# Moving the first block's weight sums: five of the up product's ten made in place during the first convolution, five spaced over the first down product, and the down product's unit steps interleaved

**Profiler page.** How to read it: one execution, slowest core, us unless ns; L and a number is a source line. 1 busy time by engine, 2 the same in 40 slices (tenths; PEclk the granted TensorE clock), 3 DMA queues, 4 the chain that set the end, 5 groups by cost and what they waited for, 6 DMA issues and landing times. The chain is left out here.

```text
span 2146.0 us, 32027 instructions
## 1 busy us (share of the span) xinstructions
PE 1847.1 (86%) x13512; PEld 1242.5 (58%) x13514; DVE 1270.7 (59%) x2144; ACT 693.3 (32%) x818; POOL 273.2 (13%) x207
## 2 busy tenths in 40 slices
PE   6647972747599999999999999999999999999992
PEld 3425861323287558855784578557855686568640
DVE  7564876544378446844694459545865486547504
ACT  5333554221135213522352225322442234214301
POOL 0021000000002110210021103110221021111201
PEclk9667996878799999999999999999999999999996
DMA  9553657656677646765576567665776476646642
GB/s 263 200 139 113 242 210 254 221 161 206 209 247 241 206 167 238 234 207 200 206 235 210 187 231 249 207 196 188 245 245 187 170 262 226 196 176 227 229 183 68
DMA packets 129457, 444.48 MB, mean 207 GB/s; under 512 B 15714, under 2 KB 48546, under 8 KB 102050
## 3 DMA queue, kind: packets, MB, share of 16 engines
q1 hardware_dynamic: 107650, 394.20, 53.3%
q10 hardware_dynamic: 21664, 48.24, 9.1%
HBM read 386.53 MB, written 55.87 MB: 206 GB/s over the span
## 5 line engine op out<-in xcount | busy, mean ns | idle before, releaser
L1431 PE MATMUL banks<-arena 128*128 128x512 f16 x3360 | 770.7, 387 | 59.7 <-DMA arena<-weight_stream 32.1
L1399 PE MATMUL banks<-arena 128*128 128x256 f16 x5880 | 649.6, 273 | 18.2 <-DVE arena L1613 17.8
L1399 PEld LDWEIGHTS banks<-arena 128*128 128x128 f16 x5880 | 572.6, 98 | 92.6 <-DVE arena L1613 15.2
L1431 PEld LDWEIGHTS banks<-arena 128*128 128x128 f16 x3360 | 326.9, 100 | 438.0 <-issue 55.6
L963 POOL TENSOR_TENSOR arena<-arena 128x256 f32<-128x256 f32 x128 | 137.3, 1103 | 689.1 <-DMA arena<-in_x 689.1
L1726 DVE TENSOR_TENSOR arena<-banks,arena 128x512 f32<-128x512 f32 x80 | 55.2, 691 | 280.8 <-PE banks L1431 280.8
L1302 PE MATMUL wide_bank<-arena 128*128 128x512 f16 (+7 forms) x1344 | 178.1, 290 | 23.8 <-ACT arena L1005 22.4
L1657 DVE TENSOR_TENSOR arena<-arena 128x768 f16<-128x768 f32 (+1 forms) x160 | 185.1, 1198 | 15.1 <-ACT arena L1154 8.3
L1613 DVE TENSOR_TENSOR arena<-banks,arena 128x512 f32<-128x512 f32 x175 | 120.7, 689 | 97.3 <-PE banks L1399 91.1
L1302 PEld LDWEIGHTS wide_bank<-arena 128*128 128x128 f16 x1344 | 119.4, 99 | 94.7 <-ACT arena L1005 23.4
L942 POOL TENSOR_TENSOR arena<-arena 128x512 f16<-128x512 f32 (+1 forms) x34 | 54.7, 1612 | 765.7 <-ACT arena L1045 375.4
(11 more groups left out here) (218 smaller groups left out, 1630.6 us busy)
## 6 DMA issues: line engine op xcount, KB each, us to landing
arena<-weight_stream SPq DMA_DIRECT2D x210, 1280.0 KB, 6.2
arena<-k_padded ACTq DMA_DIRECT2D x62, 512.0 KB, 6.3
arena<-in_x SPq DMA_DIRECT2D x68, 256.0 KB, 4.8
arena<-in_L_ffn_up_w SPq DMA_DIRECT2D x32, 512.0 KB, 7.4
arena<-in_L_ffn_down_w SPq DMA_DIRECT2D x16, 1024.0 KB, 6.7
out<-arena SPq DMA_DIRECT2D x64, 256.0 KB, 3.5
arena<-in_x ACTq DMA_DIRECT2D x60, 256.0 KB, 7.4
weight_stream<-arena SPq DMA_DIRECT2D x30, 512.0 KB, 3.1
```

What stands on the lines that cost most here:

```text
L1399: ins = pe.matmul(o, wt[:, a, k, :], ops[:, A_OP[i], m, k, :], start=(i < 3 and k == j == 0), stop=(k == 3 and j == 2), skip_group_check=True)
L1431: ins = pe.matmul(o, hops[:, u, A_OP[i], a, g * P:g * P + P], wt[:, m, :], start=(i < 3 and u == n == 0), stop=(u == UNITS - 1 and n == 2) ...
```

**Starting point.**

- median of 3 runs: 2145.43 us (2142.93 to 2153.06)
- profiled execution: 2147.82 us, span 2146.0 us
- PE busy: 1847.1 us (86%)
- DVE busy: 1270.7 us (59%)
- ACT busy: 693.3 us (32%)
- POOL busy: 273.2 us (13%)
- DMA: 444.48 MB, mean 207 GB/s
- DVE subtractions of 128x512 f32 (line 1477): 114, mean 692 ns

**Reference program.**

```python
k = K(log_dt, C, log_A_real, A_imag, 1024)            # 64 kernels of 1024
hid = (irfft(rfft(u*mask) * rfft(k))[..., :L] + u*mask*D) * mask   # causal convolution
w  = sum(top_k(hid @ gate_w, 2))                      # routing weight, 8 experts
shared = relu(hid @ up_w)**2 @ down_w                 # 1024 -> 2048 -> 1024
routed = (((hid @ fc1_w) @ expert_w) * w) @ fc2_w     # 1024 -> 512 -> 512 -> 1024
out = x + layernorm(shared + routed, ln_gamma, ln_beta)
```

**Change tried.**

- Up's sums of units 0 to 4 are made in place from the raw weights in SBUF during the first convolution, staged in down's four-block stage. Units 5 to 9 are loaded again (`load_late`) and made at steps 6, 11, 16, 21 and 26 of the first down product's 28. Before, the ten were made at steps 1 to 23, each loaded again, two of them from a DRAM copy that start-up wrote; the copy is gone.
- The first convolution's steps are reordered: the energy, norm and square of pair t-1 now run during the convolution of pair t, and the end of the norm's small chain is made once for four pairs.
- During the first up product, down's units are taken in twos: both plain splits first, the sums of one overlapped with the splits and stores of the other.

```diff
@@ startup, sync @@
-            sp.wait_ge(ring_free, 16)
-            sp.dma_start(w1_dram.ap(), w1_raw.rearrange("p w h k m -> p w (h k m)")).then_inc(w1_out, 16)
...
-            sp.wait_ge(w1_out, 16)
@@ main @@
-        sum_raw = arena.view(GB, F32, 4, 512)
-        sum_four = arena.view(RING, F16, 4, 2, 512)
+        late_raw = arena.view(GB, F32, 4, 512)
+        late_four = arena.view(RING, F16, 4, 2, 512)
...
+        EARLY = 5
...
-        FIRST = ((("down", 0), ("split", 5), ("down", 1), ("split", 6)), (("down", 2), ("split", 7), ("down", 3), ("split", 8)),
-                 (("down", 4), ("split", 9), ("down", 5)), (("down", 6), ("down", 7)), (("down", 8), ("down", 9)))
-        def sum_step(h):
-            for u in range(UNITS):
-                if h == 1 + 5 * u // 2:
-                    return u
-            return None
+        def sum_raw(u):
+            return split_raw(u) if u < EARLY else late_raw
+        def sum_stage(u):
+            return down_four if u < EARLY else late_four
+        def four_stage(d):
+            return late_four if d == UNITS - 1 else down_four
+        def late_unit(h):
+            return EARLY + (h - 6) // 5 if h >= 6 and (h - 6) % 5 == 0 and h <= 26 else None
+        LATE_LOADS = {17: 5, 20: 6, 22: 7, 24: 8, 27: 9}
@@ sync @@
-            for u in range(5):
+            for u in range(EARLY):
                 store_split(u)
+                if u:
+                    store_sum(u - 1)
...
+            def down_pair(a, splits):
+                store_three(a)
+                store_three(a + 1)
+                store_four(a)
+                if a + 2 < UNITS:
+                    load_down(a + 2)
...
+                store_four(a + 1)
+                if a + 2 < UNITS:
+                    load_down(a + 3)
...
-            load_sum(0)
             for gi in range(17, GROUPS):
                 load_weights(0, gi)
-                if gi < 17 + UNITS:
-                    u = gi - 17
-                    store_sum(u)
-                    if u + 1 < UNITS:
-                        load_sum(u + 1)
+                if gi in LATE_LOADS:
+                    u = LATE_LOADS[gi]
+                    if u > EARLY:
+                        store_sum(u - 1)
+                    load_late(u)
@@ scalar, vector: the first down product @@
-                    if B == 0 and sum_step(h) is not None:
-                        sum_high(sum_step(h))
+                    if B == 0 and late_unit(h - 1) is not None:
+                        sum_high(late_unit(h - 1))
...
-                    if B == 0 and h and sum_step(h - 1) is not None:
-                        sum_low(sum_step(h - 1))
-                    if B == 0 and sum_step(h) is not None:
-                        sum_diffs(sum_step(h))
+                    if B == 0 and late_unit(h - 1) is not None:
+                        sum_low(late_unit(h - 1))
+                    if B == 0 and late_unit(h) is not None:
+                        sum_diffs(late_unit(h))
@@ tensor: the first convolution @@
                 convolve(t, 0)
+                if t:
+                    energy(t - 1)
                 convolve(t, 1)
...
-                energy(t)
+            energy(3)
@@ vector: the first convolution, then down's units @@
-            scale_x(1)
             split_low(0)
+            sum_diffs(0)
+            scale_x(1)
             for t in range(4):
                 if t < 3:
                     x_low(t + 1)
                 mask_hid(t, 0)
+                if t:
+                    norm_hid(t - 1)
+                    norm_eps(t - 1)
+                sum_low(t)
                 mask_hid(t, 1)
                 if t < 2:
                     scale_x(t + 2)
                 split_low(t + 1)
-                norm_hid(t)
-                norm_eps(t)
+                sum_diffs(t + 1)
+            norm_hid(3)
+            norm_eps(3)
+            sum_low(4)
...
+            def down_pair(a, splits):
+                three_low(a)
+                four_diffs(a)
+                if a:
+                    hop_low(0, a // 2 - 1, 1)
+                three_low(a + 1)
+                four_low(a)
+                if a == 0:
+                    route_weights(0)
+                for u in splits[:1]:
+                    split_low(u)
+                four_diffs(a + 1)
+                four_low(a + 1)
+                for u in splits[1:]:
+                    split_low(u)
```

More of the change, by code:

```diff
@@ L135, in build @@
     wst = nc.dram_tensor("weight_stream", (P, 2 * PRODUCTS * UNITS, L), F16)
-    w1_dram = nc.dram_tensor("routed_weights", (P, 2, 2 * L), F32)
     with ExitStack() as top:
@@ L148, in build, with startup @@
             amax=sb("amax", [P, 2], F32), slab_in=[top.enter_context(nc.semaphore(f"slab_in{k}")) for k in range(2)])
-        startup(nc, arena, k_dram, w1_dram, x, itok, log_dt, C, log_A_real, A_imag, D, gate_w, up_w, down_w, fc1_w, fc2_w,
+        startup(nc, arena, k_dram, x, itok, log_dt, C, log_A_real, A_imag, D, gate_w, up_w, down_w, fc1_w, fc2_w,
                 expert_w, **keep)
-        main(nc, arena, k_dram, wst, w1_dram, x, up_w, down_w, fc2_w, ln_gamma, ln_beta, out, **keep)
-def startup(nc, arena, k_dram, w1_dram, x, itok, log_dt, C, log_A_real, A_imag, D, gate_w, up_w, down_w, fc1_w, fc2_w, expert_w,
+        main(nc, arena, k_dram, wst, x, up_w, down_w, fc2_w, ln_gamma, ln_beta, out, **keep)
+def startup(nc, arena, k_dram, x, itok, log_dt, C, log_A_real, A_imag, D, gate_w, up_w, down_w, fc1_w, fc2_w, expert_w,
             x_mask, mask, id16, ones16, ones32, gate, pair_scale, scales, rho, tau, amax, slab_in):
@@ L238, in startup @@
         sums_in, sums_out, k_scaled, k_split, k_out = map(sem, ("sums_in", "sums_out", "k_scaled", "k_split", "k_out"))
-        decay_asked, grams, w1_out = sem("decay_asked"), sem("grams"), sem("w1_out")
+        decay_asked, grams = sem("decay_asked"), sem("grams")
         gate_scaled, gate_hi = sem("gate_scaled"), sem("gate_hi")
@@ L628, in _, with main @@
             link(dve.tensor_tensor(s_theta, s_up, s_c, ALU.mult))
-def main(nc, arena, k_dram, wst, w1_dram, x, up_w, down_w, fc2_w, ln_gamma, ln_beta, out,
+def main(nc, arena, k_dram, wst, x, up_w, down_w, fc2_w, ln_gamma, ln_beta, out,
          x_mask, mask, id16, ones16, ones32, gate, pair_scale, scales, rho, tau, amax, slab_in):
@@ L667, in main @@
         down_four = arena.view(GB, F16, 4, 2, 512)
-        sum_raw = arena.view(GB, F32, 4, 512)
-        sum_four = arena.view(RING, F16, 4, 2, 512)
+        late_raw = arena.view(GB, F32, 4, 512)
+        late_four = arena.view(RING, F16, 4, 2, 512)
         theta = sb("theta", [P, PAIRS], F32)
-        nu, nu_diag, nu_col = sb("nu", [P, P], F32), sb("nu_diag", [P, P], BF16), sb("nu_col", [P, 1], F32)
+        nu, nu_diag, nu_col = sb("nu", [P, P], F32), sb("nu_diag", [P, P], BF16), sb("nu_col", [P, 4], F32)
         tmp = sb("tmp", [P, 1], F32)
@@ L782, in splits_for_hops, with sums_for_hops @@
             return (1, 5, 7, 9, 10)[p]
-        FIRST = ((("down", 0), ("split", 5), ("down", 1), ("split", 6)), (("down", 2), ("split", 7), ("down", 3), ("split", 8)),
-                 (("down", 4), ("split", 9), ("down", 5)), (("down", 6), ("down", 7)), (("down", 8), ("down", 9)))
-        def sum_step(h):
-            for u in range(UNITS):
-                if h == 1 + 5 * u // 2:
-                    return u
-            return None
+        def sums_for_hops(p):
+            return (1, 5, 5, 5, 5)[p]
+        def sum_raw(u):
[7 more added lines that the diff above has]
+        LATE_LOADS = {17: 5, 20: 6, 22: 7, 24: 8, 27: 9}
         @block.sync
@@ L812, in load_down, with store_three @@
                              src.rearrange("(c p) m -> p c m", p=P)[:, c:c + far + 1:far, :]).then_inc(raw_in[d % 2], 16)
-            def store_down(d):
+            def store_three(d):
                 at = 70 + d
@@ L819, in store_down, with store_four, load_late @@
                 sp.dma_start(wst.ap()[:, at + 30:at + 51:20, :], src[:, 1:3, :]).then_inc(three_stored[d % 2], 16)
+            def store_four(d):
+                at = 70 + d
                 sp.wait_ge(four_lo, d + 1)
-                src = down_four.rearrange("p b a m -> p b (a m)")
+                src = four_stage(d).rearrange("p b a m -> p b (a m)")
                 sp.dma_start(wst.ap()[:, at + 20:at + 61:20, :], src[:, 0:3, :]).then_inc(four_stored, 16)
                 sp.dma_start(wst.ap()[:, at + 10:at + 11, :], src[:, 3:4, :]).then_inc(four_stored, 16)
[L825 to L833, removed]
+            def load_late(u):
+                sp.wait_ge(four_stored, 32 * UNITS)
+                sp.wait_ge(sum_lo, u)
+                dst = late_raw.rearrange("p (h q) (k m) -> p h (q k) m", h=2, k=4)
                 for half in range(2):
@@ L840, in store_sum @@
                 at = first_row(u)
-                src = sum_four.rearrange("p b a m -> p b (a m)")
+                src = sum_stage(u).rearrange("p b a m -> p b (a m)")
```

(188 more changed lines are left out.)

**Predicted.** The prediction took PE's waiting for weights to be prepared, before the second block, as the bound. It summed 98 us from the first down product and 12 us before it to 110: 2145 - 110 = 2035 us, range 2000 to 2078.

**After the run.** The edit saved 4.7% of the run time.

The changed kernel takes 2044.85 us (2044.37 to 2045.24), the kernel before 2144.18 us beside it: a ratio of 0.953, with a 95% interval of 0.9501 to 0.9559. It is about 4.7% faster, 99 us. The prediction was 2035 us with a range of 2000 to 2078 us.

What follows compares the result with a forecast made beforehand.

Steps and rivals of the forecast that it cites:

- The floor: First down product: without the sums' hold it could take about 125 us, as the second block's does, instead of some 238.
- The sums as the pace: First down product: the extra 113 us is the chain of ten sums, with PE's weight loads queued behind their stores.
- A sum in five steps just fits: First down product: one late sum per five of 28 steps has 22 us, which should just hold its passes, load and store.
- 140 us: First down product after the change: the 125 us floor plus 15 us, so 98 us saved.
- the allowance of 15 us for DMA: First down product: added over the floor because DMA carries more per microsecond there than in a later block.
- 12 us back: Before the first down product: of PE's 27.6 us wait, 12 us saved as interleaved steps hide stores and loads.
- fit in the gaps: First convolution: the five early sums' 26 us on DVE and 10 us on ACT use idle time, counted as zero.

**Why the prediction was right, and what was off in it.**

The main cause of the 99 us is that the first down product no longer pays for ten sums made one after another. With five of them made during the first convolution and the other five spaced, it took 154.4 us instead of 236.9, 82.5 us of the 102.9 by which the two profiled spans differ. PE's idle time inside it fell from 91 to 27 us (its length less PE's busy time), and PE's busy time for the same work from 145.5 to 126.9 us, at a mean granted clock of 0.90 of full speed instead of 0.78. The prediction said 98 us for this product and 110 us in all, against 99 measured.

- **The floor, right.** The prediction set the product against a later block's, at 125 us. The second block's down product took 123.9 us before and 125.5 us after. It was placed at 695 to 820 us from coarse windows; it ran from 683 to 807 us. Both ends were off by 12 to 13 us and the errors cancelled, so the length was right by luck.

- **The sums as the pace, right; the way they act, mostly wrong.** The prediction took the chain of ten sums, with ACT waiting 116.4 us in it, as the pace, and let it reach PE through the weight loads, queued behind the stores of the sums. Before, PE waited 32.1 us for weights inside the product, but 46.1 us for a copy by ACT and 12.9 us for DVE, both steps of the next block's convolution that is threaded between the half products. ACT and DVE take their steps in program order; eight of the ten sums stood on DVE waiting for their raw block, up to 17.1 us, and the convolution's steps waited behind them. In the longest of these waits the DMA engines were busy throughout (245 GB/s over 431 to 448 us). The sums' ten passes on ACT followed each other by 19.8 us on average. ACT stood 11.2 us at one sum, and the copy for which PE waited 10.9 us came right behind it. The Trainium skill says, in "PSUM — Partial Sum Buffer", section "Engine vs sequencer instructions", that the queues of ScalarE and VectorE are strictly first in, first out. The trace agrees, with that copy behind that sum. A run bears it out: with all ten sums kept and each weight load only moved one store ahead, the wait for weights fell to 11.6 us, but the product still took 232.5 us and the kernel was 0.8% slower (1.0052 to 1.0105). So that reordering of the weight loads alone does not help; changing the number and place of the sums did.

- **"A sum in five steps just fits", right.** With the five late sums' loads and passes left out, the product took 152.2 us, 2.2 us less. With these five put back to the old pace it took 176.9 us and the kernel 2064.4 us: the spacing is worth about 22 us. The fewer sums are worth about 60 by the difference; no run took them alone.

- **"140 us", 14 us too little, and the allowance of 15 us for DMA covered only part of what came.** The sums were nearly hidden. What was missed is a wait of 19.1 us behind the first half product: the load of the second block of weights stood in SP's queue behind the last two stores of down's sums, though it needs neither. With that one load moved ahead of both stores the product took 142.2 us and the kernel 2031.5 us (ratio 0.9464, 0.9443 to 0.9485). That is some 17 us over the second block's product: PE then still waited 8.1 us for two copies by ACT and 6.2 us for a later block of weights, while DMA was busy 97% of the time. The like wait, 6.4 us at 98%, stood in the run without the late sums' loads and passes, so their loads alone did not make it; what else did was not tried.

- **"12 us back" in front of the product, mis-sized.** The gap did shrink, from 27.6 to 13.9 us, but the same queue gave most of it back behind the first half product. With down's steps one after the other again, the product started 18.2 us later, took only 140.4 us, and ended 4.3 us later; the kernel took 2049.9 us against 2044.9, with intervals that overlap. The interleaving is worth about 5 us between these medians, not clear of the noise, and the prediction added two terms that share one wait.

- **The early sums "fit in the gaps", wrong in itself, right in the sum by luck.** The prediction counted the first convolution as unchanged, since DVE, ACT and PE had idle time there. The first convolution became 5 us shorter, not equal. With four of the five early sums' passes left out it took 60.5 us instead of 70.6, so they do cost some 10 us. Before it was 75.6 us; by the difference the rest of the change there, the reordered norm and energy above all, gained about 15 us, which no run measured alone.

- **Not forecast:** 3 us each in start-up and in the first up product, and 4.5 us lost over the rest. None was tried alone.

**What to carry to other kernels.**

Work done once and threaded into another stage costs by the queue it stands in: here ACT and DVE, waiting in order for a sum's input, also held the steps behind it, and the stage paid through those steps, a convolution's copies and its norm (59.0 us of PE's waiting, against 32.1 for weights). Read the waits of the engine that must not stop, by what released them, before naming the queue at fault. Two gains on one chain are not added: look whether what a faster stage hands over is used at once, or waits for something issued behind the same stores.

**What the runs showed of the hardware that was not expected.**

In the first convolution of the changed kernel three of DVE's subtractions took 5.88 us together while GpSimd was masking rows, where three others, with GpSimd idle, took 2.15 us:

```profile
118.50 5.88 DVE L1527 TENSOR_TENSOR arena<-arena 128x512 f32<-128x512 f32 x3
...
119.18 4.65 POOL L959 TENSOR_TENSOR arena<-arena,x_mask 128x1024 f32<-128x1024 f32 x2 [60.53 <-DMA arena<-in_x]
...
138.52 2.15 DVE L1527 TENSOR_TENSOR arena<-arena 128x512 f32<-128x512 f32 x3
```

Over the whole kernel the mean of these subtractions rose from 692 to 771 ns. The Trainium skill, "SBUF — State Buffer", section "SBUF: two separate sides", states that DVE and GpSimd share a pair of ports which one operation holds for its whole length while the other engine's blocks, also for a DVE operation with two inputs in SBUF against a GpSimd operation that reads SBUF. These rows agree, with 3.7 us lost beside 4.65 us of GpSimd's work. No run took GpSimd's work away.
